# Last attention of a two-layer vision transformer: an own order of stages for each engine, split projections, and a regrouped second norm

**Trace summary.** One profiled execution on the slowest core, in us unless ns is written; L12 is line 12 of the kernel. 1 busy time (PEld: TensorE's weight loads), 2 busy tenths in 40 slices (PEclk: granted clock), 3 DMA queues, 4 the chain that ended last, 5 costly groups with the idle time before them and its releaser, 6 DMA issues. The chain is left out here.

```text
span 970.5 us, 19578 instructions
## 1 busy us (share of the span) xinstructions
PE 772.5 (80%) x5993; PEld 676.9 (70%) x5994; DVE 490.9 (51%) x1557; ACT 297.2 (31%) x817; POOL 362.4 (37%) x538
## 2 busy tenths in 40 slices
PE   3888788647999949898599988998656899999910
PEld 3666566436999838676378877887555799999910
DVE  2666466451112156989556777776535122112167
ACT  1223222202333314555243444443200233333300
POOL 0434334203444322434135566655310344444351
PEclk9999899657999967989656777776555799999965
DMA  6334520105666331000011012122001466666334
GB/s 200 109 119 148 150 92 28 33 20 168 176 181 181 90 103 33 18 14 5 2 18 18 17 42 42 40 40 65 22 22 58 132 186 180 175 180 183 118 92 115
DMA packets 84439, 87.77 MB, mean 90 GB/s; under 512 B 41649, under 2 KB 69450, under 8 KB 84236
## 3 DMA queue, kind: packets, MB, share of 16 engines
q1 hardware_dynamic: 71644, 66.74, 25.6%
q0 software_dynamic: 5760, 13.77, 4.4%
q10 hardware_dynamic: 6960, 6.32, 2.4%
HBM read 67.89 MB, written 14.21 MB: 85 GB/s over the span
## 5 line engine op out<-in xcount | busy, mean ns | idle before, releaser
L921 ACT ACTIVATE scratch<-banks,scratch 128x128 f32<-128x128 f32 x360 | 99.4, 376 | 206.4 <-PE banks L898 206.4
L907 PE MATMUL banks<-w_sb,scratch 128*128 x720 | 132.6, 335 | 0.0
L907 PEld LDWEIGHTS banks<-w_sb,scratch 128*128 128x128 f32 x720 | 115.4, 190 | 7.0
L868 POOL DMA_INDIRECT results<-scratch,result_of x60 | 59.2, 987 | 154.5 <-DVE scratch L942 150.6
L942 DVE TENSOR_TENSOR scratch<-banks,rows_sb 128x192 f32<-128x192 f32 x60 | 21.5, 358 | 180.8 <-PE banks L907 180.8
L892 PE MATMUL banks<-scratch,w_slots 128*128 128x128 f32 x720 | 92.8, 280 | 0.0
L892 PEld LDWEIGHTS banks<-scratch,w_slots 128*128 128x128 f32 x720 | 87.8, 197 | 0.0
L860 POOL DMA_INDIRECT scratch<-tokens,token_of x60 | 58.5, 975 | 75.5 <-issue 48.6
L491 ACT ACTIVATE scratch<-banks 96x256 f32<-96x256 f32 (+3 forms) x117 | 42.2, 373 | 142.3 <-PE banks L381 72.7
L1156 ACT ACTIVATE scratch<-banks,scratch 96x260 f32<-96x260 f32 (+3 forms) x97 | 52.9, 600 | 53.6 <-PE banks L1058 23.6
L1466 PE MATMUL banks<-scratch,w_small_sb 96*96 96x128 f32 (+3 forms) x272 | 55.9, 372 | 13.3 <-ACT scratch L1627 13.3
(11 more groups left out here) (265 smaller groups left out, 1501.8 us busy)
## 6 DMA issues: line engine op xcount, KB each, us to landing
w_slots<-in_w SPq DMA_DIRECT2D x60, 288.0 KB
w_slots<-in_w SPq DMA_DIRECT2D x180, 96.0 KB
w_sb<-in_w SPq DMA_DIRECT2D x12, 576.0 KB, 4.2
scratch<-in_x_feat SPq DMA_DIRECT2D x16, 384.0 KB, 3.1
tokens<-x_tok SPq DMA_DIRECT2D x17, 192.0 KB
scratch<-results ACTq DMA_DIRECT2D x16, 192.0 KB, 2.6
scratch<-scratch ACTq DMA_DIRECT2D x16, 168.0 KB, 2.4
tokens<-x_tok SPq DMA_DIRECT2D x17, 96.0 KB
```

The lines of the kernel that those rows point to most:

```text
L868: g.indirect_dma_start(out=y_dram, out_offset=bass.IndirectOffsetOnAxis(ap=RESULT[:, k - 4:k - 3], axis=0), in_=YG[t % 2], in_offset=None) ...
L907: mm = pe.matmul(PS[:, 6 + k2, 0:D], HIDT[k2][:, k], W2[:, bass.ds(e, 1), k].rearrange("p a d -> p (a d)"), start=k == 0, stop=k == FFK - 1)
L921: last = act.activation(HIDT[k2][:, n], PS[:, 2 + 2 * k2 + n // PAIRS_FF, n % PAIRS_FF * P:(n % PAIRS_FF + 1) * P], func, bias=bias[k2][:, ...
```

**Old kernel.**

| | before |
|---|---|
| time, median of 3 | 974.45 us (974.23 to 977.76) |
| profiled execution | 972.38 us, its span 970.5 us |
| PE busy | 772.5 us (80%) |
| DVE busy | 490.9 us (51%) |
| ACT busy | 297.2 us (31%) |
| POOL busy | 362.4 us (37%) |
| mean granted TensorE clock | 0.816 |

**Task.**

```python
def _zscore_last(t, n):
    m = t.mean(axis=-1, keepdims=True)
    var = ((t - m) ** 2).sum(axis=-1, keepdims=True) / (n - 1)
    return (t - m) / (jnp.sqrt(var) + EPS_Z)
...
Q = (src @ Wq.T + bq).reshape(B, T, H, hd)          # H = 12, hd = 16, T = 65
K = (src @ Wk.T + bk).reshape(B, T, H, hd)
V = (src @ Wv.T + bv).reshape(B, T, H, hd)
logits = jnp.einsum('bqhd,bkhd->bhqk', Q, K) * scale
logits = gamma * _zscore_last(logits, T)
probs = jax.nn.softmax(logits, axis=-1)
attn = jnp.einsum('bhqk,bkhd->bqhd', probs, V).reshape(B, T, D)
attn = attn @ Wo.T + bo
x = _layernorm(src + attn, ln1_g, ln1_b)
gate_scores = jax.nn.softmax(x @ Wg.T + bg, axis=-1)
```

**Change tried.** The one list of stages becomes four, one for TensorE and one each for ScalarE, VectorE and GpSimd, with other orders and partly other lags. `qkv` becomes `kproj`, `vproj` and `qproj`, each a stage of its own; TensorE projects the keys with a lag of one, the rest with two. The waits for the shared banks are gathered in two helpers. The copy of the fifth and sixth block of transposed probabilities (128 x 256) goes from VectorE to ScalarE. In the second norm VectorE subtracts the mean and multiplies by the gain, and GpSimd then computes the root and multiplies by it, ahead of the bias. The logits lag by eight passes instead of six.

```diff
-        ORDER_Z = [("norm", 1), ("norm2", 6), ("square", 3), ("exp", 4), ("qkv", 2), ("oT", 5), ("stats", 0),
-                   ("scored", 3), ("centre", 2), ("pT", 4), ("own", 4), ("cls", 3), ("kept", 2), ("root", 3),
-                   ("x2T", 6), ("pv", 4), ("oproj", 5), ("mask", 2), ("logits", 6), ("scale", 3),
-                   ("xT", 1), ("scores", 2)]
+        ORDER_Z = [("cls", 3), ("vproj", 2), ("kept", 2), ("pT", 4), ("oT", 5), ("qproj", 2), ("logits", 8),
+                   ("pv", 4), ("x2T", 7), ("oproj", 5), ("xT", 1), ("scores", 2), ("kproj", 1)]
+        ORDER_Z_ACT = [("square", 3), ("kproj", 2), ("kept", 2), ("exp", 4), ("vproj", 2), ("pT", 4), ("qproj", 2),
+                       ("oT", 5), ("mask", 2), ("x2T", 7), ("xT", 1)]
+        ORDER_Z_DVE = [("scored", 3), ("centre", 2), ("pT", 4), ("norm", 1), ("logits", 8), ("oT", 5), ("stats", 0),
+                       ("pv", 4), ("scale", 3), ("oproj", 5)]
+        ORDER_Z_POOL = [("qcls", 1), ("norm2", 6), ("own", 4), ("root", 3), ("stats", 0), ("scale", 3)]
         ALL = TILES
-        PAIRS_ONLY = ("norm", "stats", "qkv", "centre", "own", "xT", "mask", "cls")
-        NZ = {s: TILES + (s not in PAIRS_ONLY) for s, _ in ORDER_Z}
+        PAIRS_ONLY = ("norm", "stats", "kproj", "vproj", "qproj", "qcls", "centre", "own", "xT", "mask", "cls")
+        NZ = {s: TILES + (s not in PAIRS_ONLY) for o in (ORDER_Z, ORDER_Z_ACT, ORDER_Z_DVE, ORDER_Z_POOL) for s, _ in o}
...
+            def bank0_taken(stage, u):
+
+                wait(pe, z_xT_ready, issued_before(ORDER_Z, NZ, "xT", stage, u))
+                wait(pe, z_v_taken, issued_before(ORDER_Z, NZ, "vproj", stage, u))
+                wait(pe, z_oT_ready, before_z("oT", stage, u))
+                wait(pe, z_x2T_ready, before_z("x2T", stage, u))
+
+            def bank1_taken(stage, u):
+
+                wait(pe, z_k_taken, issued_before(ORDER_Z, NZ, "kproj", stage, u))
+                wait(pe, z_q_taken, issued_before(ORDER_Z, NZ, "qproj", stage, u))
+
             def to_features(u):
                 pe.wait_ge(z_src, u + 1)
-                wait(pe, z_xT_ready, u)
-                wait(pe, z_v_taken, issued_before(ORDER_Z, NZ, "qkv", "xT", u))
-                wait(pe, z_oT_ready, before_z("oT", "xT", u))
-                wait(pe, z_x2T_ready, before_z("x2T", "xT", u))
+                bank0_taken("xT", u)
                 for c in range(C):
                     mm = pe.transpose(PS[0:96, 0, c * P:(c + 1) * P], X1[:, tile_of(u), 96 * c:96 * c + 96], ident)
                 mm.then_inc(z_xT_done, 1)
 
-            def qkv(u):
+            def features(u, a):
+                x, n = (z_clsT, IMAGES) if u == 0 else (z_xT[u % 2], P)
+                for oc in range(C):
+                    for c in range(C):
+                        at = a * D + 96 * oc
+                        mm = pe.matmul(PS[0:96, 1, (a * C + oc) * P:(a * C + oc) * P + n],
+                                       w_small_at("qkv2", c, at, at + 96), x[0:KC[c], c],
+                                       start=c == 0, stop=c == C - 1)
+                return mm
+
+            def keys(u):
                 pe.wait_ge(z_xT_ready, u + 1)
+                bank1_taken("kproj", u)
+                features(u, 1).then_inc(z_k_done, 1)
+
+            def queries(u):
+                pe.wait_ge(z_xT_ready, u + 1)
+                bank1_taken("qproj", u)
+                features(u, 0).then_inc(z_q_done, 1)
+
+            def values(u):
+                pe.wait_ge(z_xT_ready, u + 1)
+                bank0_taken("vproj", u)
                 x, n = (z_clsT, IMAGES) if u == 0 else (z_xT[u % 2], P)
-                wait(pe, z_q_taken, u)
-                wait(pe, z_k_taken, u)
-
-                def features(a, done):
-                    for oc in range(C):
-                        for c in range(C):
-                            at = a * D + 96 * oc
-                            mm = pe.matmul(PS[0:96, 1, (a * C + oc) * P:(a * C + oc) * P + n],
-                                           w_small_at("qkv2", c, at, at + 96), x[0:KC[c], c],
-                                           start=c == 0, stop=c == C - 1)
-                    mm.then_inc(done, 1)
-
-                features(1, z_k_done)
-                wait(pe, z_oT_ready, before_z("oT", "qkv", u))
-                wait(pe, z_x2T_ready, before_z("x2T", "qkv", u))
-                wait(pe, z_v_taken, u)
                 for c in range(C):
                     mm = pe.matmul(PS[0:n, 0, C * P:C * P + D], x[0:KC[c], c], w_small_at("qkv2", c, 2 * D, 3 * D),
                                    start=c == 0, stop=c == C - 1)
                 mm.then_inc(z_v_done, 1)
-                pe.wait_ge(z_k_taken, u + 1)
-                features(0, z_q_done)
 
...
             def p_t(u):
                 pe.wait_ge(z_ex_ready, u)
-                wait(pe, z_pT_ready_a, u - 1)
+                wait(pe, z_pT_ready, u - 1)
                 wait(pe, z_o_ready, before_z("pv", "pT", u))
-                wait(pe, z_pT_ready_v, u - 1)
                 wait(pe, z_var2, before_z("oproj", "pT", u))
...
             def out_t(m):
                 pe.wait_ge(z_o_ready, m)
-                wait(pe, z_oT_ready, m - 1)
-                wait(pe, z_xT_ready, before_z("xT", "oT", m) + 1)
-                wait(pe, z_v_taken, before_z("qkv", "oT", m) + 1)
-                wait(pe, z_x2T_ready, before_z("x2T", "oT", m))
+                bank0_taken("oT", m)
                 transposed(m, z_o[m % 2], z_oT_done)
...
+                        wait(act, z_k_done, u - 1)
+                        wait(act, z_v_done, u - 1)
                         wait(act, z_q_done, u - 1)
                         copy(z_xT[i][0:96], ps).then_inc(z_xT_ready, 1)
-                elif stage == "qkv":
+                elif stage == "kproj":
                     n = IMAGES if u == 0 else P
-                    ps = PS[0:96, 1].rearrange("p (a c t) -> p a c t", a=2, c=C)
                     act.wait_ge(z_k_done, u + 1)
                     wait(act, z_centred, u - 2)
+                    ps = PS[0:96, 1].rearrange("p (a c t) -> p a c t", a=2, c=C)
                     copy(k_clsT if u == 0 else z_kT[i], ps[:, 1, :, 0:n]).then_inc(z_k_taken, 1)
+                elif stage == "vproj":
+                    n = IMAGES if u == 0 else P
                     act.wait_ge(z_v_done, u + 1)
                     copy(z_cls_v if u == 0 else V_ALL[:, u - 1], PS[0:n, 0, C * P:C * P + D]).then_inc(z_v_taken, 1)
+                elif stage == "qproj":
+                    n = IMAGES if u == 0 else P
                     act.wait_ge(z_q_done, u + 1)
                     wait(act, z_s_done, u - 2)
-
+                    ps = PS[0:96, 1].rearrange("p (a c t) -> p a c t", a=2, c=C)
                     act.activation(q_clsT if u == 0 else z_qT[i], ps[:, 0, :, 0:n], ACT.Copy, scale=sign[0:96])\
                         .then_inc(z_q_taken, 1)
...
-                    copy(pT[i][:, 0:4], PS[:, 7].rearrange("p (b t) -> p b t", b=4)).then_inc(z_pT_ready_a, 1)
+                    copy(pT[i][:, 4:6], PS[:, 2, 0:2 * P].rearrange("p (b t) -> p b t", b=2))
+                    copy(pT[i][:, 0:4], PS[:, 7].rearrange("p (b t) -> p b t", b=4)).then_inc(z_pT_ready, 1)
...
+                wait(v, z_x2_ready, m - 2)
                 v.bn_aggr(z_mv2[i][0:n], z_stats[0:n]).then_inc(z_var2, 1)
-
-            def normed(m):
-                n, i = rows_of(m), m % 2
-                v.wait_ge(z_rstd2_ready, m)
-                wait(v, z_x2_ready, m - 2)
-                v.tensor_scalar(x2n[i][0:n], xs[i][0:n], z_mv2[i][0:n, 0:1], z_rstd2[i][0:n], ALU.subtract, ALU.mult)\
-                    .then_inc(z_x2n, 1)
+                v.wait_ge(z_var2, m)
+                v.scalar_tensor_tensor(x2n[i][0:n], xs[i][0:n], z_mv2[i][0:n, 0:1], ROW("ln1_g")[0:n],
+                                       ALU.subtract, ALU.mult).then_inc(z_x2n, 1)
...
-                elif stage == "pT":
-                    v.wait_ge(z_pT_done, u)
-                    wait(v, z_pv_done, u - 2)
-                    v.tensor_copy(pT[i][:, 4:6], PS[:, 2, 0:2 * P].rearrange("p (b t) -> p b t", b=2))\
-                        .then_inc(z_pT_ready_v, 1)
...
-            def root2(m):
-                n, i = rows_of(m), m % 2
-                g.wait_ge(z_var2, m)
-                wait(g, z_rstd2_ready, m - 1)
-                chain.link(g.tensor_scalar(z_eps2[0:n], z_mv2[i][0:n, 1:2], EPS_LN, None, ALU.add))
-                g.tensor_tensor(z_rstd2[i][0:n], z_eps2[0:n], c_minus_half[0:n], ALU.pow).then_inc(z_rstd2_ready, 1)
-
             def scaled(m):
                 n, i = rows_of(m), m % 2
                 g.wait_ge(z_x2n, m)
-                wait(g, z_x2_ready, m - 1)
-                chain.link(g.tensor_tensor(x2g[0:n], x2n[i][0:n], ROW("ln1_g")[0:n], ALU.mult))
+                chain.link(g.tensor_scalar(z_eps2[0:n], z_mv2[i][0:n, 1:2], EPS_LN, None, ALU.add))
```

(47 more changed lines are left out.)

**Forecast.** TensorE, at a clock it doesn't hold, was taken to bound the last attention. A pass falls from 11.7 to about 10.1 us, saving 22 us over some 14 passes, less some 7 us given back: 959 us, range 944 to 974.

**Effect.** Run time went down by 4.3%.

| | before | after |
|---|---|---|
| time, median | 975.59 us (4 runs, 974.23 to 977.76) | 934.29 us (4 runs, 929.83 to 936.72) |
| ratio | | 0.9569, 95% interval 0.9528 to 0.9611 |
| profiled execution, its span | 972.38 us, 970.5 us | 929.83 us, 928.0 us |
| PE, DVE, ACT, POOL busy | 772.5, 490.9, 297.2, 362.4 us | 743.1, 476.0, 302.3, 366.1 us |
| mean granted TensorE clock | 0.816 | 0.844 |

The gain lies within the last attention. The first transposes of its normed tiles start at 484.1 us before and at 486.1 us after, the last ones at 658.5 and 622.0: 38.5 us less for the same 17 tiles. From there to the last matmul of the routing that follows (752.8 and 710.4 us) it is 94.3 and 88.4 us: another 5.9 us. Less the 2.0 us of the later start that makes 42.4 of the 42.5 us by which the spans differ.

What follows compares the result with a forecast made beforehand.

Steps and rivals of the forecast that it cites:

- TensorE at a changing clock bounds the last attention: In the last attention TensorE sets the pass, busy 10.7 of 11.7 us, at a granted clock of 0.83 and 0.67.
- Clock raised to 0.85: In the last attention's passes the mean clock rises from 0.75 to 0.85, cutting TensorE's busy part to about 9.6 us.
- Less idle time raises the clock: In the last attention, halving TensorE's idle time goes with a clock raised from 0.75 to an estimated 0.85.
- The query projection waits for the key copy behind the exponential, and taking the copy ahead frees it: In the last attention, with ScalarE's key copy first and keys projected one pass early, nothing of its own pass holds it.
- Idle time halved to 0.5 us a pass: In the last attention TensorE's idle time, 1.0 us of an 11.7 us pass, is halved.
- 7 us given back in the drain and in the longer loop: Two further drain passes and waits in the loop of exponential, transposes, values, scaling cost some 7 us.
- The regrouped norm costs VectorE well under 1 us: In the last attention's second norm, a tensor operand replaces the two-scalar normalisation of 1.53 us, taking well under 1 us.
- The rival, that the loop over the exponential closes tighter than TensorE's work,: In the last attention TensorE waits before the transposes, clock stays 0.7, drain adds two passes: about 981 us; slower, chance 0.11.

**Why the prediction was right in its direction and wrong in its size.**

The main cause of the measured 41 us is that the loop through the engines, which every pass has to close, became shorter, above all because the three small VectorE instructions that make the factors of the scores now run ahead of the sum and norm that wait for the output projection. The exponential comes earlier, TensorE no longer stops for about 2 us at a time between 540 and 620 us, and its clock stays at the higher level there. A pass that ran mostly at the higher level took 10.92 us before and takes 8.43 now, and the passes of 12.9 us mostly at the lower level, which came in between, are gone. Undoing only this swap in the changed kernel brought it from 934.3 to 967.6 us; making only this move in the kernel before that already had the regrouped norm brought it from 980.1 to 958.0 us. The swap is not the whole: the rest of the change (the moved copy, the early keys and the other orders) took 958.0 to 934.3 us once it was in place, and without the swap the whole rest was worth 7.1 us.

- **TensorE at a changing clock bounds the last attention: right at the lower level only, and the step that failed.** At the lower level TensorE is busy without a gap (4.00 us in windows of 4). At the higher level it stops and waits, and the loop through the engines sets the pass; the prediction had no term for it and priced a pass by TensorE's busy and idle time in the mean over both levels. With 192 matmuls added where TensorE stopped, the clock was 1.00 from 540 to 565 us and a pass still took 10.93 us. Against the mean pass of 11.7 us, the clock alone would so bring some 0.8 us a pass; the other 2.5 us, down to 8.43, are the shorter loop (an estimate from these passes).
- **Clock raised to 0.85: the term of the sum that was mis-sized.** It measured 1.00 in each 20 us from 540 to 620, where it had been 0.66 to 0.83 before, and a pass went from 11.7 to 8.44 us instead of 10.1. A clock that swings because of a stop in the loop did not rise by a share when the stop went; it stayed up. With 1.00 in the prediction's sum a pass comes to 8.8 us and the 14 passes to 41 us in place of 22. That this is the measured total is partly luck: the sum gets it with TensorE as the bound, and at the same clock with the loop as it was a pass took 10.93 us.
- **Less idle time raises the clock: right.** With those 192 matmuls, 47.1 us of extra busy time, the kernel took 968.2 us instead of 975.7, at a clock of 0.87 instead of 0.72. The Trainium skill, in "TensorE: Matmul & The Clock Gate", section "HAM oscillation — how this bites in real kernels", describes matmul bursts with waits between them whose clock drops again in every pass of the loop. This trace agrees in that the clock drops again and again, here in about every second pass, with waits for other engines in place of the transfers there.
- **The query projection waits for the key copy behind the exponential, and taking the copy ahead frees it: the wait was real, the cure was not enough.** With only the key copy moved ahead the kernel took 970.1 us, 5.6 less: TensorE then stopped 1.19 us for the value copy, also behind the exponential, and 1.82 us before the product with the values. The prediction named GpSimd as what the exponential waits for and did not follow the chain one step further, to VectorE's order.
- **Idle time halved to 0.5 us a pass: the number came, for another reason.** TensorE is busy 18.66 of 20 us, so idle 1.34, which is 0.57 us in a pass of 8.44. But the 1.0 us it started from was a mean over both levels. TensorE's own work at the higher level is 7.9 us a pass in the changed kernel; in a pass of 10.9 us it would be idle for about 3 (an estimate), and that is what the shorter loop took away.
- **7 us given back in the drain and in the longer loop: wrong in sum.** From the last transposes of normed tiles to the last matmul of the routing it took 5.9 us less, though the logits lag by two more passes. What those two passes cost by themselves was not measured; from 640 to 660 us the changed kernel is in this drain, at a clock of 0.50 with TensorE busy 13.1 of 20 us.
- **The regrouped norm costs VectorE well under 1 us: wrong in the changed kernel, and the form of the instruction is not why it was slow.** It takes 0.95 us there, against 1.53 for the old one. But where GpSimd was idle the new one took 0.42 us and the old one 0.38: the time came from running beside GpSimd's scaling. Alone in the kernel before, where it stands ahead of the factors, the regrouping made the time 4.5 us longer. With the old norm in the changed kernel VectorE waited 1.64 us for GpSimd's root, and the time was 948.4 us; in that place the regrouping is worth 14 us, as the root leaves the loop.
- **The rival, that the loop over the exponential closes tighter than TensorE's work,** is what the changed kernel does with the factors late: a stop of 1.61 us before the transposes. As changed, the stop is 0.53 us and the clock holds.

Open: how the rest, from 958.0 us (regrouped norm and factors early) to 934.3, divides among the moved copy, the early keys and the separate orders. At a clock of 1.00 the way from the attention output to the exponential already takes 2.29 us in the kernel at 958.0 us, as in the changed one; the way on from the exponential to the next attention output takes 8.08 us against 6.14, and there the rest acts. In the kernel at 958.0 us the product with the values started 0.11 us after VectorE's copy ended, following a stop of 1.64 us, which points to the copy; no run isolates it. Nor was the swap made in the kernel before with its old norm, so whether it needs the regrouping there is not shown.

**What to carry to other kernels.**

Where the granted clock lies between its two levels, print it in windows of a few microseconds beside TensorE's busy time: a stop at the higher level followed by a dense stretch at the lower one is a cycle, and here it hid a loop that was too long behind a high busy share. Follow that loop through every engine's program order to the instruction that is ready to run but stands behind another that waits; moving three instructions of 0.2 us each was worth some 22 to 33 us here. Such a cure should be priced by two lengths at the clock of the clean stretches, and not by a share of the way to that clock: what the bounding engine's own work takes there, and what the loop takes (here 7.9 us of TensorE's work against a loop of 10.9).

**What the runs showed of the hardware.**

- A stop does not bring the clock down every time. With the regrouped norm and the factors early, TensorE was busy only 14.87 of 20 us between 540 and 560 us and the clock was 1.00 throughout, while in other stretches of the same kernel it was 0.74 to 0.83 with 17.7 to 18.5 us busy. What decides between them was not tested.
- The same VectorE instruction of the regrouped norm (scalar, tensor, tensor; 128 x 192) took a median of 420 ns where GpSimd was idle (changed kernel, factors late) and 946 ns where it ran beside GpSimd's scaling (changed kernel). In an ordinary pass of the changed kernel it ran from 590.10 to 591.05, and the scaling that had started before it ended at 590.84. The Trainium skill, "SBUF — State Buffer", section "Who interferes with whom", says that a VectorE instruction with two inputs in SBUF contends with a GpSimd instruction that reads SBUF, and that the one which comes second waits; the two medians agree with it.
- The old normalisation (one tensor, two scalars; 128 x 192) shows the same: a median of 1530 ns in the kernel before, where GpSimd's scaling ran beside it, and 380 ns in the changed kernel with the old norm, where GpSimd stood waiting for it.
